# One main stage instead of mixer and feed-forward stages, early weight splits, and a per-power wait for GpSimd

## The chip, the cores and the metric

The kernel runs on one core of one Trainium2 chip. The metric is the device time of one execution in microseconds (us), lower is better, as the median of several runs. One further execution was taken by the hardware profiler; all rows of the trace come from it.

## What is computed

The input x (8, 256, 64, 2) and parameters give one transformer-like layer over 8 x 256 = 2048 tokens of width E = 512, in float32:

```
h = token mixer: K = 2 Re( sum_n Ct[h,n] * V[h,n,l] ),  V = exp(log(dA) * l), l < 512
h = layernorm(h + mamba2(h))      # 64 heads of 64, state 128, chunks of 64
h = layernorm(h + ffn(h))         # silu(h Wg) * (h Wu), hidden 2048, then Wd
```

The mamba2 block projects h to a gate (4096), a hidden part (4096), B and C (128 each) and a step dt per head; it runs a causal convolution of 4 taps over the hidden part, B and C, a masked product with decays inside each chunk, multiplies by silu(gate), scales by the root of the mean square over 4096 columns (an RMS norm), and projects back to 512. The RMS scale is one number per token, so the kernel applies it after the last projection.

## The kernel before, in words

Five engines each run their own program and meet at semaphores. The program is cut into four blocks (stages), and at the end of a block all engines wait for each other.

**Token stage** (`phase_token`, L92). V holds the powers 0 to 31 of dA, and Q holds C*B times the powers 32, 64, ... up to 480, for 128 of the 256 channels in each half of the partitions. VectorE squares dA eight times (loop of L327 to L334: L329, L330 and L333, each with both inputs in SBUF; the semaphore `s_pw` counts the powers, nine in all, POW = 9). It then grows V from the first five powers (L336 to L349), which ScalarE has copied to PSUM. GpSimd grows Q in five calls of `more` (L243), six instructions each: the call with m = 5 needs power 5 alone, then come m = 6, 7 and twice 8. Before all of them it waits at L238 for all nine powers. ScalarE negates a part of Q (L218) after GpSimd, waits for V (`s_v`, L219), spreads Q (L212, L214), and VectorE (L359) and GpSimd (L270) form products for 16 groups, whose sums TensorE takes with `Vs`, a copy of V that SyncE's queue makes in SBUF (L189, 64 DMAs).

**Decays** (`phase_decays`, L425). Projections of dt, B and C, the softplus and the exponentials of the decays, the convolution `conv(n)` of B and C on VectorE (L566, two SBUF inputs, three taps), the chunk products G. ScalarE's `take(n)` (L515, L516) moves projections out of PSUM. GpSimd only clears `acc` (L613). SyncE loads the mixer's first weight tile into `stage` (L490).

**Mixer** (`phase_mixer`, L660). The hidden and gate columns are 32 tiles j of 128 (NJ = 32), the tokens four blocks tb of 512 (NT = 4). A unit k is one (j, tb); 128 units, eight in a row for a pair of tiles. All fp32 products are done as three fp32r products of rounded and remainder parts (`split_matmuls`, L414: whi*hhi, whi*hlo, wlo*hhi over four blocks of 128 rows, 12 matmuls). A weight tile is loaded into `stage`, rounded by ScalarE into `whi` (L794) and its remainder taken by GpSimd into `wlo` (L912), three slots each. For tile 0 VectorE takes the remainder (L841), at the start of the stage; tile 1 is loaded (L764) only after that, and is split in unit 0. In unit k TensorE does: project(k, 0) into `ph[k % 2]` (L950); the transposes of hs (L956); project(k, 1) into `pg` (L960); the chunk product Y of unit k-1 into `trY` (L968); and two output products `po` of an earlier pair (L981), 12 matmuls. VectorE does, in this order: Z of unit k-1 (scan, L863), Hdt (L867), the convolution of unit k (L878), y of unit k-1 (L892, L896), one `accumulate` into acc (L849), the remainder of y (L902), another accumulate. ScalarE: the square of y (L803), cv (L810), hs (L828), the gate (L830), y rounded (L834). GpSimd: M (L923) after Z, and the sum of squares sqa (L929).

**Norm and feed-forward** (`phase_norm_ffn`, L995). First TensorE sums sqa over the partitions for all 16 token tiles (L1148, 32 matmuls of 2 columns), VectorE and ScalarE turn the sums into the RMS scales (`inverse_root`, L988 to L992). `old(n)` (L1134, 8 matmuls of 128 columns) adds the high and low parts of h back into a PSUM bank; `residual(n)` (L1311, L1313) scales acc, adds h and takes statistics; `variance` and `scales` give the layer norm of four tiles; `scaled(n)` (L1210, ScalarE) applies it; `back(n)` (L1143) transposes; `new(n)` (L1216, ScalarE) and `low(n)` (L1317, VectorE) write the high and low parts for the next matmuls. The feed-forward loop has 64 units (16 hidden tiles, 4 token blocks): `f_pg`, `f_pu` (12 matmuls each) and two output products `f_po` (12 together). The first projection needs low(0) to low(3). In the first six units ("windows") the norms of the other three token blocks run beside the projections. At the end come the last norm and the stores.

Of the kernel before, what the change touches and what calls it, by code (L numbers as in the profile page):

```python
# [21 lines left out]
F32 = mybir.dt.float32  # L22
# [4 lines left out]
P = 128  # L27
# [64 lines left out]
def phase_token(nc, d, g):  # L92

    with ExitStack() as ctx:
# [141 lines left out]
        def _(pool):  # L236
            tt = nc.gpsimd.tensor_tensor
            pool.wait_ge(s_pw, POW)  # L238
# [186 lines left out]
def phase_decays(nc, d, g):  # L425

    with ExitStack() as ctx:
# [45 lines left out]
        s_acc = sem("dc_acc")  # L473
        A_READY = 7
# [10 lines left out]
        def _(sp):  # L485
# [4 lines left out]
            sp.dma_start(g.stage[:, 0:2 * E + NPAR], d["w_mix"][0]).then_inc(s_stage, 16)  # L490
            sp.wait_ge(s_d, PACKED)
# [6 lines left out]
            sp.wait_ge(s_stage, 16)  # L498

        @block.scalar  # L500
        def _(act):
# [16 lines left out]

            take(0)
# [4 lines left out]
            take(2)  # L524
            act.wait_ge(s_d, 1)
# [85 lines left out]
        @block.gpsimd  # L611
        def _(pool):
            nc.gpsimd.memset(g.acc[:], 0.0).then_inc(s_acc, 1)  # L613

# [45 lines left out]
def phase_mixer(nc, d, g):  # L660

    with ExitStack() as ctx:
# [6 lines left out]
        def bank(name):  # L670
# [6 lines left out]
        whi = sb("whi", [P, WSLOTS, 2 * E], F32R)  # L677
        wlo = sb("wlo", [P, WSLOTS, 2 * E], F32R)
        par = sb("par_j", [P, 4, NPAR])
# [50 lines left out]

        def split_at(k):

            if k % PAIR == 3:
                return k // PAIR * 2 + 2
            if k % PAIR == PAIR - 1:
                return k // PAIR * 2 + 3
            return NJ

        @block.sync
        def _(sp):  # L740
# [20 lines left out]
            sp.wait_ge(s["whi"], 1)  # L761
            sp.wait_ge(s["wlo"], 1)
            sp.wait_ge(s["par"], 1)
            load_w(1)  # L764
            for k in range(UNITS):
# [4 lines left out]
                if pair + 1 < PAIRS:  # L770
                    if r in (1, 5):
                        j = 2 * pair + (2 if r == 1 else 3)
                        sp.wait_ge(s["whi"], j)
                        sp.wait_ge(s["wlo"], j)
                        sp.wait_ge(s["par"], j)
                        load_w(j)
# [7 lines left out]
            sp.wait_ge(s["whi"], NJ)  # L784
            sp.wait_ge(s["wlo"], NJ)
            sp.wait_ge(s["par"], NJ)
            sp.dma_start(wst[:, 0:2 * E], d["w_ffn"][0]).then_inc(s["w"], 16)
            sp.wait_ge(s["w"], 16 * NJ)

        @block.scalar  # L790
        def _(act):
            def split_w(j):
                wait(act, s["w"], j * 16)
                nc.scalar.activation(whi[:, j % WSLOTS], wst[:, 0:2 * E], ACT.Copy).then_inc(s["whi"], 1)  # L794
                nc.scalar.activation(par[:, j % 4], wst[:, 2 * E:], ACT.Copy).then_inc(s["par"], 1)

            split_w(0)
            for k in range(UNITS + 2):
                v, u = k - 1, k - 2
                if there(u):  # L800
                    act.wait_ge(s["ylo"], u + 1)
                    wait(act, s["sqa"], u)
                    nc.scalar.activation(sq[:], y[:], ACT.Square).then_inc(s["sq"], 1)  # L803
                if there(k):
# [4 lines left out]
                    act.wait_ge(s["par"], j + 1)  # L809
                    nc.scalar.activation(flat(cv[:]), ph[k % 2][:], ACT.Identity, bias=par[:, j % 4, 4:5],  # L810
                                         scale=par[:, j % 4, 3:4]).then_inc(s["cv0"], 1)
                    if k == 0:
                        split_w(1)
# [4 lines left out]
                    if k % PAIR < 2:  # L818
# [3 lines left out]
                        act.wait_ge(s["par"], 2 * pair + tile + 1)  # L822
# [7 lines left out]
                    nc.scalar.activation(sg[:, k % 2, :], pg[:], ACT.Silu).then_inc(s["sg"], 1)  # L830
                if there(v):
# [3 lines left out]

        @block.vector
        def _(dve):
            tt = nc.vector.tensor_tensor
            stt = nc.vector.scalar_tensor_tensor
            dve.wait_ge(s["whi"], 1)  # L840
            tt(wlo[:, 0], wst[:, 0:2 * E], whi[:, 0].bitcast(F32), ALU.subtract).then_inc(s["wlo"], 1)  # L841
            dve.wait_ge(s["eye"], 16)
            nc.vector.tensor_copy(one[:, 1:, :], one[:, 0:1, :].to_broadcast([P, 2 * CP - 1, CHUNK])).then_inc(s["init"], 1)
            dve.wait_ge(s["init"], 1)

            def accumulate(odd, at, n, m):
                dve.wait_ge(s["po"], at + 1)
                wait(dve, s["acc"], at - 15)
                tt(g.acc[:, n, :], g.acc[:, n, :], po[m % 2][:], ALU.add).then_inc(s["acc"], 1)  # L849

            for k in range(UNITS + 3):
                v = k - 1
                sums = products(k)
                if there(v):
                    j, tb = unit(v)
                    scales = dtz[:, j // 2 % 2, j % 2, :, tb, :]
                    dve.wait_ge(s["dtz"], 32 * (j // 2) + 32)
                    wait(dve, s["Z"], v)
                    nc.vector.tensor_copy(one[:, :, 0], scales[:, 1]).then_inc(s["one"], 1)
                    dve.wait_ge(s[f"dec{v % 2}"], 32 * (v // 2) + 32)  # L860
                    wait(dve, s["M"], v)
                    dve.wait_ge(s["one"], v + 1)
                    nc.vector.tensor_tensor_scan(Z[:].rearrange("p h c l -> p (h c l)"), dec[:, v % 2, :],  # L863
                                                 one[:].rearrange("p n l -> p (n l)"), 0.0, ALU.mult, ALU.add).then_inc(s["Z"], 1)
                    dve.wait_ge(s["tr"], v + 1)
                    wait(dve, s["Y"], v - 1)
                    tt(Hdt[:, v % 2], tr.rearrange("p (c h d) -> p c h d", c=CP, h=2),  # L867
                       scales[:, 0].rearrange("p (h c) -> p c h", h=2).unsqueeze(3).to_broadcast([P, CP, 2, HD]),
                       ALU.mult).then_inc(s["Hdt"], 1)
                if there(k):  # L870
                    j = unit(k)[0]
                    dve.wait_ge(s["cv0"], k + 1)
                    projected = ph[k % 2][:].rearrange("p (c h) -> p c h", c=2)
                    for tap in range(3):
                        late = 3 - tap
                        if tap:
                            dve.wait_ge(s["conv"], 3 * k + tap)
                        stt(cv[:, :, late:], projected[:, :, 0:H - late], par[:, j % 4, tap:tap + 1], cv[:, :, late:],  # L878
                            ALU.mult, ALU.add).then_inc(s["conv"], 1)
                    if k % PAIR < 2:  # L880
                        pair, tile = k // PAIR, k % PAIR
                        dve.wait_ge(s["wohi"], 2 * pair + tile + 1)
                        stt(wolo[pair % 2][:, tile], wost[:, tile], par[:, j % 4, 5:6], wohi[pair % 2][:, tile].bitcast(F32),
                            ALU.mult, ALU.subtract).then_inc(s["wolo"], 1)
                if there(v):
                    j = unit(v)[0]
                    dve.wait_ge(s["Y"], v + 1)
# [9 lines left out]
                for one_sum in sums[0:1]:  # L897
                    accumulate(*one_sum)
# [582 lines left out]
```

## Time and profile before

| | us |
|---|---|
| median of 3 runs | 2007.88 (2007.56 to 2008.83) |
| the profiled execution | 2006.75 |
| its span in the trace | 2004.9 |

| engine | busy us | share of the span |
|---|---|---|
| PE (TensorE matmuls) | 1883.9 | 94% |
| DVE (VectorE) | 1371.6 | 68% |
| ACT (ScalarE) | 690.4 | 34% |
| POOL (GpSimd) | 534.0 | 27% |

Times in the trace are from the start of the span. A row of the timeline gives start, duration, engine, line, operation, output<-inputs and shapes, how many instructions are merged in it, and in brackets how long the engine was idle before and what ended that. PEclk is the granted TensorE clock as a share of the full one.

### The profile page before, as it was taken

The page shows a single profiled execution, that of the slowest core. Times are in us where ns is not written, and L with a number is a line of the kernel's source. Part 1 is how long each engine was busy: PE and PEld are TensorE (multiplying, and loading weights), DVE is VectorE, ACT ScalarE, POOL GpSimd, SP SyncE. Part 2 cuts the span into 40 slices and gives each one's busy share as a digit, 9 for nine tenths or more (in the row PEclk, how much of TensorE's full clock was granted, in tenths as well). Part 3 has the DMA queues.
Part 4 walks back from the last instruction along what each step waited for, and adds up shares of the span by engine and source line. Part 5 has one row for each costly group of instructions (what it writes and reads, how often), then busy time and mean ns, then how long its engine had stood idle before and what let it go on. Part 6 is the DMA issues. An engine that isn't in the chain of part 4 may idle for free. (4 is left out here: it accounts for less than half of the span.)

```text
span 2004.9 us, 34147 instructions
## 1 busy us (share of the span) xinstructions
PE 1883.9 (94%) x13044; PEld 1520.7 (76%) x13044; DVE 1371.6 (68%) x2192; ACT 690.4 (34%) x1116; POOL 534.0 (27%) x371
## 2 busy tenths in 40 slices
PE   0677999999999999999999999999889999999998
PEld 0455778887888788878878887887768888888886
DVE  8857888888888888888788888887553333333335
ACT  1755333333333333333333333333342212121114
POOL 5751332333333333332333233332100000000000
PEclk9998999999999999999999999999689999999999
DMA  1512111111111111211111211200100001000102
GB/s 42 138 46 81 52 53 48 50 53 49 51 50 43 60 50 38 66 50 38 60 55 38 60 50 43 61 27 32 33 21 22 22 22 32 21 22 22 32 1 84
DMA packets 52016, 91.08 MB, mean 45 GB/s; under 512 B 15760, under 2 KB 16656, under 8 KB 51728
## 3 DMA queue, kind: packets, MB, share of 16 engines
q1 hardware_dynamic: 51856, 88.90, 14.7%
q8 instruction: 106, 1.74, 0.4%
q14 instruction: 54, 0.44, 0.1%
HBM read 74.72 MB, written 5.77 MB: 40 GB/s over the span
## 5 line engine op out<-in xcount | busy, mean ns | idle before, releaser
L923 POOL TENSOR_TENSOR M<-Z,G 128x512 f32<-128x512 f32 x128 | 164.4, 1285 | 817.6 <-DVE Z L863 817.6
L878 DVE SCALAR_TENSOR_TENSOR cv<-ph,par_j,cv 128x506 f32<-128x506 f32 (+2 forms) x384 | 285.4, 743 | 14.2 <-ACT cv L810 5.1
L1324 DVE TENSOR_TENSOR f_y<-f_sg,f_pu 128x512 f32<-128x512 f32 x64 | 44.0, 687 | 275.7 <-PE f_pu L420 275.7
L420 PE MATMUL pg<-hhi,whi 128*128 128x512 f32 x512 | 212.8, 416 | 0.0
L420 PE MATMUL ph<-hhi,whi 128*128 128x512 f32 x512 | 201.3, 393 | 6.1 <-DVE wlo L841 3.7
L420 PE MATMUL pg<-hhi,wlo 128*128 128x512 f32 x512 | 201.3, 393 | 0.0
L420 PE MATMUL ph<-hhi,wlo 128*128 128x512 f32 x512 | 200.9, 392 | 0.0
L420 PE MATMUL ph<-hlo,whi 128*128 128x512 f32 x512 | 200.4, 391 | 0.0
L420 PE MATMUL pg<-hlo,whi 128*128 128x512 f32 x512 | 199.8, 390 | 0.0
L810 ACT ACTIVATE cv<-ph,par_j 128x512 f32<-128x512 f32 x128 | 99.7, 779 | 255.8 <-PE ph L420 255.8
L828 ACT ACTIVATE hs<-cv 128x512 f32<-128x512 f32 x128 | 80.8, 631 | 281.0 <-DVE cv L878 280.9
L849 DVE TENSOR_TENSOR acc<-acc,po 128x512 f32<-128x512 f32 x256 | 173.5, 678 | 5.0 <-PE po L981 5.0
L867 DVE TENSOR_TENSOR Hdt<-trY,dtz_j 128x512 f32<-128x512 f32 x128 | 88.5, 691 | 127.9 <-PE trY L956 127.9
L863 DVE TENSOR_TENSOR_SCAN Z<-dec,one 128x512 f32<-128x512 f32 x128 | 156.8, 1225 | 16.9
L929 POOL TENSOR_TENSOR sqa<-sqa,sq 128x512 f32<-128x512 f32 x128 | 165.6, 1294 | 4.9 <-ACT sq L803 4.9
L981 PE MATMUL po<-wohi,ys 128*128 128x512 f32 x512 | 166.9, 407 | 0.0
L981 PE MATMUL po<-w2hi,ys 128*128 128x512 f32 x512 | 166.8, 407 | 0.0
L1115 POOL TENSOR_TENSOR f_wlo<-stage,f_whi 128x1024 fp32r<-128x1024 f32 x16 | 38.3, 2393 | 473.6 <-ACT f_whi L1202 473.6
L892 DVE SCALAR_TENSOR_TENSOR y<-hs,par_j,trY 128x256 f32<-128x256 f32 x256 | 112.5, 485 | 50.9 <-PE trY L968 50.9
L834 ACT ACTIVATE ys<-y 128x512 fp32r<-128x512 f32 x128 | 76.6, 599 | 144.3 <-DVE y L896 144.3
L1334 DVE TENSOR_TENSOR acc<-acc,f_po 128x512 f32<-128x512 f32 x128 | 87.8, 686 | 47.3 <-PE f_po L1194 44.4
L1221 ACT ACTIVATE f_sg<-f_pg 128x512 f32<-128x512 f32 x64 | 38.2, 597 | 233.3 <-PE f_pg L420 233.2
(218 smaller groups left out, 4043.8 us busy)
## 6 DMA issues: line engine op xcount, KB each, us to landing
dec<-decay SPq DMA_DIRECT2D x256, 128.0 KB, 2.9
stage<-in_w_mix SPq DMA_DIRECT2D x32, 516.0 KB, 4.2
Vs<-V SPq DMA_DIRECT2D x64, 128.0 KB, 2.3
wost<-in_w_out SPq DMA_DIRECT2D x16, 512.0 KB, 3.9
stage<-in_w_ffn SPq DMA_DIRECT2D x16, 512.0 KB, 3.5
f_wost<-in_w_down SPq DMA_DIRECT2D x8, 512.0 KB, 3.7
out<-acc SPq DMA_DIRECT2D x3, 1024.0 KB, 4.3
x<-in_x SPq DMA_DIRECT2D x1, 1024.0 KB, 4.9
```

The costliest lines, as they stand in the source:

```text
L420: mm = nc.tensor.matmul(out, w_of(w, k), h_of(h, k), start=(k == 0 and n == 0), stop=(k == KE - 1 and n == 2))
L810: nc.scalar.activation(flat(cv[:]), ph[k % 2][:], ACT.Identity, bias=par[:, j % 4, 4:5], scale=par[:, j % 4, 3:4]).then_inc(s["cv0"], 1)
L828: nc.scalar.activation(hs[:, k % 2, :], flat(cv[:]), ACT.Silu).then_inc(s["hs"], 1)
L849: tt(g.acc[:, n, :], g.acc[:, n, :], po[m % 2][:], ALU.add).then_inc(s["acc"], 1)
L863: nc.vector.tensor_tensor_scan(Z[:].rearrange("p h c l -> p (h c l)"), dec[:, v % 2, :], one[:].rearrange("p n l -> p (n l)"), 0.0, ALU.mu ...
L867: tt(Hdt[:, v % 2], tr.rearrange("p (c h d) -> p c h d", c=CP, h=2), scales[:, 0].rearrange("p (h c) -> p c h", h=2).unsqueeze(3).to_broad ...
L878: stt(cv[:, :, late:], projected[:, :, 0:H - late], par[:, j % 4, tap:tap + 1], cv[:, :, late:], ALU.mult, ALU.add).then_inc(s["conv"], 1)
L892: stt(half(y[:], q), half(hs[:, v % 2, :], q), par[:, j % 4, 6:7], trY[:, q, 0:CP * CHUNK].rearrange("p (c l) -> p c l", c=CP), ALU.mult, ...
L923: tt(M[:], Z[:], g.G[:, CP * tb:CP * tb + CP, :].unsqueeze(1).to_broadcast([P, 2, CP, CHUNK]), ALU.mult).then_inc(s["M"], 1)
L929: tt(g.sqa[:, tb, :], g.sqa[:, tb, :], sq[:], ALU.add).then_inc(s["sqa"], 1)
L981: mm = nc.tensor.matmul(po[m % 2][:], ys[a][:, (odd - 1 + tile) % 4, cols], b[pair % 2][:, tile, :], start=(tile == 0 and a == 0 and b is ...
L1334: tt(g.acc[:, n, :], g.acc[:, n, :], po[m % 2][:], ALU.add).then_inc(s["acc"], 1)
```

## The change

It has three parts. (1) GpSimd's `more` waits for the one power that it uses instead of all nine ahead of the first call. (2) In the decays stage ScalarE and GpSimd split the mixer's weight tiles 0 and 1, and SyncE loads tile 1 between them; the mixer then starts with both ready, and its own splits, loads and waits for the two tiles are gone (VectorE's L841 too). (3) The mixer and the norm/feed-forward stage are one block. The feed-forward part uses the mixer's buffers and PSUM banks. The sums of squares and the norm of the first token block are worked off inside the mixer's last units; the sums of squares of the other 12 tiles follow after the last unit. From unit 125 on, project(k, 0) uses one bank only, as `ph[1]` serves `old`.

```
@@ token stage, GpSimd
-            pool.wait_ge(s_pw, POW)
             pool.wait_ge(s_one, 1)
 ...
             def more(src, dst, m):
+                pool.wait_ge(s_pw, m + 1)
@@ decays, SyncE, after the load of tile 0
+            sp.wait_ge(s_whi, 2)
+            sp.wait_ge(s_wlo, 1)
+            sp.dma_start(g.stage[:, 0:2 * E + NPAR], d["w_mix"][1]).then_inc(s_stage, 16)
@@ decays, ScalarE: split_w(0) stands before take(0), split_w(1) after take(2)
+            def split_w(j):
+                act.wait_ge(s_stage, 16 * j + 16)
+                nc.scalar.activation(g.whi[j][:], g.stage[:, 0:2 * E], ACT.Copy).then_inc(s_whi, 1)
+                nc.scalar.activation(g.par[:, j], g.stage[:, 2 * E:2 * E + NPAR], ACT.Copy).then_inc(s_whi, 1)
@@ decays, GpSimd, after the memset of acc
+            for j in range(2):
+                pool.wait_ge(s_whi, 2 * j + 2)
+                nc.gpsimd.tensor_tensor(g.wlo[j][:], g.stage[:, 0:2 * E], g.whi[j][:].bitcast(F32), ALU.subtract)...
@@ main stage (phase_mixer and phase_norm_ffn become phase_main)
+        turn = lambda n: ph[1 if n < CP or n % 2 == 0 else 0]
+        NORM_AT = UNITS - 4
+        def input_bank(k):
+            return ph[k % 2 if k < NORM_AT else 0]
@@ SyncE, in the loop
+                if k == UNITS - 6:   # first feed-forward weights, then w_down[0]
@@ TensorE, in the loop over the units
-                    wait(pe, s["conv"], 3 * k - 3)
+                    wait(pe, s["conv"], 3 * k if k > NORM_AT else 3 * k - 3)
...             (after the transposes)
+                if k in (NORM_AT + 2, NORM_AT + 3):
+                    old(1 if k == NORM_AT + 2 else 3)
+                if k == UNITS:
+                    old(4)
+                    old(5)
...             (after project(k, 1))
+                    if k == NORM_AT + 1:
+                        old(0)
...             (after Y)
+                if k == NORM_AT + 2:
+                    old(2)
...             (after the output products)
+                if k == NORM_AT:
+                    square_sums(0, range(CP))
+                if k == UNITS + 1:
+                    back(0)
+                    back(1)
+            pe.wait_ge(s["y"], 3 * UNITS - 1)
+            square_sums(1, range(CP, TT))
+            back(2)
+            back(3)
+            old(6)
+            old(7)
@@ TensorE, feed-forward loop: one more wait before each group
+                    pe.wait_ge(s["sg"], UNITS)        # before f_pg
+                    pe.wait_ge(f["rms"], 2)           # before f_pu
+                    pe.wait_ge(s["acc"], CP * PAIRS * NT)   # before each f_po
@@ VectorE, in the loop over the units
+                if k == NORM_AT + 1:        # after Hdt
+                    rms_scale(0, FIRST_TB)
+                if k == UNITS:
+                    norm_scales(mid, 0)
...             (after the convolution)
+                if k in (NORM_AT + 2, NORM_AT + 3):
+                    residual(1 if k == NORM_AT + 2 else 3)
...             (at the end of the unit)
+                if k == NORM_AT:
+                    mean_square(0, FIRST_TB)
+                if k in (NORM_AT + 1, NORM_AT + 2):
+                    residual(0 if k == NORM_AT + 1 else 2)
+                if k == NORM_AT + 3:
+                    variance(mid, 0)
+            low(0); mean_square(1, OTHER_TBS); low(1); rms_scale(1, OTHER_TBS)
+            residual(4); low(2); residual(5); low(3); residual(6); residual(7)
@@ ScalarE, in the loop over the units
+                if k == NORM_AT + 1:
+                    take_rms(0, FIRST_TB)
+                if k == UNITS:
+                    take_root(mid, 0)
+                    for n in range(CP):
+                        scaled(mid, n, "n")
...             (before y is rounded)
+                if k == NORM_AT:
+                    f_split_w(0)
```

## Rows read from the trace of the kernel before

**Rows 1.** Windows: us, busy of PE, PEld, DVE, ACT, POOL; PEclk; DMA share; GB/s
```profile
180.39:200.93 20.54, 15.65 (x84) 12.10 (x85) 10.83 (x13) 6.55 (x11) 5.43 (x3) 0.83 0.40 121
...
193.80:196.30 2.50, 2.50 (x7) 1.93 (x6) 0.60 (x1) 0.00 (x0) 1.28 (x1) 0.51 0.12 45
1389.67:1399.18 9.51, 9.51 (x73) 7.59 (x72) 7.60 (x13) 3.09 (x5) 2.53 (x2) 1.00 0.00 0
1399.18:1441.44 42.26, 33.99 (x185) 30.49 (x183) 25.71 (x55) 10.79 (x17) 8.49 (x5) 0.66 0.12 37
1441.44:1515.31 73.87, 64.94 (x304) 52.97 (x304) 36.57 (x83) 31.21 (x47) 2.41 (x1) 0.90 0.05 15
```

**Rows 2.** Timeline, token stage: powers, growth of Q and V, first products
```profile
17.37 0.29 DVE L333 TENSOR_TENSOR tok_pow<-tok_w 128x128 f32<-128x128 f32 x1
...
20.71 0.53 POOL L250 TENSOR_TENSOR Q<-Q,tok_pow 128x128 f32<-128x128 f32 x1 [20.26 <-DVE tok_pow L333]
...
50.56 0.06 DVE L350 MEMSET tok_w<- 128x1 f32 x1
...
52.11 1.52 POOL L256 TENSOR_TENSOR Q<-Q,T 128x512 f32<-128x512 f32 x1
...
56.17 12.53 DVE L359 TENSOR_TENSOR T<-x,tok_qp 128x1024 f32<-128x1024 f32 x11 [5.56 <-ACT tok_qp L212]
```

**Rows 3.** Timeline: GpSimd beside VectorE, decays and mixer start
```profile
124.99 6.94 POOL L613 MEMSET acc<- 128x8192 f32 x1 [1.44 <-POOLq L94]
...
128.87 3.11 DVE L556 TENSOR_SCALAR dc_A<-dc_A 128x64 f32<-128x64 f32 x1 [3.38 <-ACT dc_A L503]
...
190.09 2.35 POOL L912 TENSOR_TENSOR wlo<-stage,whi 128x1024 fp32r<-128x1024 f32 x1 [7.89 <-ACT whi L794]
```

**Rows 4.** Line L883 alone: duration in ns, min/median/max, first and last start
```profile
L883 DVE SCALAR_TENSOR_TENSOR w2lo<-wost,par_j,w2hi x16: 741/742/2330, 190.7 to 1262.5; 128x512 fp32r<-128x512 f32 x16
```

**Rows 5.** Timeline, decays: ScalarE and VectorE where the second split goes
```profile
148.56 1.06 ACT L526 ACTIVATE dc_ex<-dc_un 128x1024 f32<-128x1024 f32 x1
150.34 0.69 DVE L573 TENSOR_SCALAR dc_un<-dc_ex 128x1024 f32<-128x1024 f32 x1
...
165.87 0.66 DVE L597 TENSOR_SCALAR packed<-dc_z,msk 128x512 f32<-128x512 f32 x1 [0.93 <-ACT dc_z L538]
```

**Rows 6.** Timeline: start of the mixer; below it, landing of the load L757
```profile
180.39 0.35 SPq L757 DMA_DIRECT2D one<-in_eye  x1
...
182.87 0.47 PE L420 MATMUL ph<-hhi,whi 128*128 128x512 f32 x1 [3.68 <-DVE wlo L841]
...
192.58 0.47 PE L420 MATMUL ph<-hhi,whi 128*128 128x512 f32 x1 [2.41 <-POOL wlo L912]
...
DMA to landing us min/median/max: 1.6/1.6/1.6
```

**Rows 7.** Timeline: last units of the mixer and first norm work
```profile
1388.30 0.62 PE L981 MATMUL po<-wohi,ys 128*128 128x512 f32 x2
...
1403.03 1.13 PE L968 MATMUL trY<-M,Hdt 64*64 64x64 f32 x32 [3.25 <-POOL M L923]
...
1414.89 0.69 DVE L849 TENSOR_TENSOR acc<-acc,po 128x512 f32<-128x512 f32 x1 [0.67 <-PE po L981]
...
1422.06 0.75 DVE L1311 SCALAR_TENSOR_TENSOR acc<-acc,nm_rrs,nm_h 128x512 f32<-128x512 f32 x1 [0.18 <-PE nm_h L1134]
1422.85 0.69 DVE L1313 BATCH_NORM_STATS2 nm_st<-acc 128x6 f32<-128x512 f32 x1
```

**Rows 8.** The chain that ended last: start us, us, what
```profile
1416.05 4.10 PE f_po L1148 x32
...
1441.44 5.38 PE f_pg L420 x12
1447.69 2.73 PE f_pu L420 x12
1450.43 1.73 PE nm_h L1134 x16
```

More of the change, by code:

```diff
@@ L821, in _ @@
                         wait(act, s["po"], PAIR * 2 * (pair - 1))
-                        act.wait_ge(s["par"], 2 * pair + tile + 1)
+                        wait(act, s["par"], 2 * pair + tile - 1)
                         nc.scalar.activation(wohi[pair % 2][:, tile], wost[:, tile], ACT.Copy,
@@ L834, in _ @@
                     nc.scalar.activation(ys[0][:, v % 4], y[:], ACT.Copy).then_inc(s["yhi"], 1)
[L836 to L887, printed above, removed]
-                    wait(dve, s["yhi"], v)
-                    wait(dve, s["sq"], v)
-                    wait(dve, s["ylo"], v)
-                    for q in range(2):
-                        stt(half(y[:], q), half(hs[:, v % 2, :], q), par[:, j % 4, 6:7],
-                            trY[:, q, 0:CP * CHUNK].rearrange("p (c l) -> p c l", c=CP), ALU.mult, ALU.add).then_inc(s["y"], 1)
-                    dve.wait_ge(s["sg"], v + 1)
-                    dve.wait_ge(s["y"], 3 * v + 2)
-                    tt(y[:], y[:], sg[:, v % 2, :], ALU.mult).then_inc(s["y"], 1)
-                for one_sum in sums[0:1]:
-                    accumulate(*one_sum)
-                if there(v):
-                    dve.wait_ge(s["yhi"], v + 1)
-                    wait(dve, s["po"], CP * ((v - 4) // 2 + 1))
-                    tt(ys[1][:, v % 4], y[:], ys[0][:, v % 4].bitcast(F32), ALU.subtract).then_inc(s["ylo"], 1)
-                for one_sum in sums[1:2]:
-                    accumulate(*one_sum)
@@ L1341, in _, with mean_square @@
-            dve.wait_ge(s["pv"], 1)
-            ts(rvar[:], pv[:, :, 0], 1.0 / INTER, EPS, ALU.mult, ALU.add).then_inc(s["rms"], 1)
-            dve.wait_ge(s["rms"], 1)
-            dve.wait_ge(s["rroot"], 1)
-            inverse_root(nc.vector, after, rrs[:], rvar[:], rroot[:], rinv[:])
-            for n in range(4):
-                residual(n)
-            variance(mid, 0)
-            scales(mid, 0)
-            for n in range(4):
-                residual(n + 4)
-                low(n)
+            def mean_square(part, at):
+                dve.wait_ge(f["pv"], part + 1)
+                ts(rvar[:, at], pv[part][:, :, 0], 1.0 / INTER, EPS, ALU.mult, ALU.add).then_inc(f["rms"], 1)
@@ L1353, in _ @@
+            low(0)
+            mean_square(1, OTHER_TBS)
+            low(1)
+            rms_scale(1, OTHER_TBS)
+            residual(4)
+            low(2)
+            residual(5)
+            low(3)
+            residual(6)
+            residual(7)
             variance(mid, 1)
-            scales(mid, 1)
+            norm_scales(mid, 1)
             for k in range(FUNITS + 2):
@@ L1362, in _ @@
                     low(n + 1)
-                if there(k):
+                if f_there(k):
                     multiply(k)
-                sums = products(k)
+                sums = f_products(k)
                 for x in sums[0:1]:
-                    accumulate(*x)
-                if there(k):
+                    f_accumulate(*x)
+                if f_there(k):
                     low_y(k)
@@ L1397, in _ @@
                     variance(last, complete(k))
-            scales(last, NT - 1)
+            norm_scales(last, NT - 1)
             dve.wait_ge(last.s_rs, NT)
@@ L1420, in build @@
         g.G = shared(ctx, "G", [P, TT, CHUNK])
+        g.whi = [shared(ctx, f"whi{i}", [P, 2 * E], F32R) for i in range(2)]
+        g.wlo = [shared(ctx, f"wlo{i}", [P, 2 * E], F32R) for i in range(2)]
+        g.par = shared(ctx, "par_j", [P, 4, NPAR])
         phase_decays(nc, d, g)
         g.sqa = shared(ctx, "sqa", [P, NT, TBW])
[L1423 to L1424 removed]
+        phase_main(nc, d, g, out)
 def kernel(**inputs):
```

729 lines of the change are left out of this document (381 added, 348 removed).

## The prediction

> **What bounds the kernel now.** I read the windows first, cut at the seams of the stages, then the timeline around each seam, then the chain of waits. In a late mixer unit (9.51 us) TensorE is busy for all of it at the full clock, while VectorE is busy 7.60 us [rows 1]: the long stretches are bound by TensorE, and the change leaves them alone. What can be won lies at the seams. From the end of unit 127's projections (1399.18) to the first feed-forward projection (1441.44) TensorE has 33.99 us of work in 42.26 us, at a mean clock of 0.66, and in the 73.87 us behind it the clock is 0.90 [rows 1]. At the mixer's start it waits 3.68 us and then 2.41 us [rows 6], and the clock is at half speed afterwards (0.51, that is 1.2 GHz, from 193.80 to 196.30) [rows 1].
>
> **Part 1, GpSimd's growth of Q.** Power 5 is written at 17.37 + 0.29 = 17.66, but GpSimd starts at 20.71, 0.09 after the ninth power; it ends at 52.11 + 1.52 = 53.63 [rows 2]. With a wait for each power it can start at 17.75, so 2.96 earlier, and end at 50.67. V is ready at 50.56 [rows 2], so ScalarE's spreading of Q and VectorE's first product (56.17) would come 2.96 earlier, and the stage is paced by VectorE's products from there. SyncE's copies of V still start at 50.56; they are just in time. That is the upper end, 2.95.
>
> The lower end comes from the port. L883 takes 742 ns in the median and 2330 once, at 190.7, and that once a GpSimd subtraction runs from 190.09 to 192.44 [rows 3, 4]; L556, 64 columns, takes 3.11 us and ends as GpSimd's memset does (131.93) [rows 3]. So a VectorE instruction of this kind stands still while GpSimd's runs. Before, GpSimd started only after the powers; now its first six instructions (about half a us each, 0.53 [rows 2]) fall among the nine in which VectorE makes powers 6 to 8, all with two SBUF inputs. If each waits for the other in turn, the ninth power is some six GpSimd instructions of 0.5 us and two of the second call, about 0.8 by their double width, later: up to 4.7. V then ends at 55.3, and the products, which start 1.3 us after the later of V's end and Q's negation (56.17 against 53.63 + 1.2), start at 56.6: 0.45 later than before. I take half of the delay, 2.4, since half of each small instruction should be overhead that needs no port: V at 53.0, products at 54.3 to 54.7. **Gain 1.5**, ends -0.5 and 2.95.
>
> The Trainium skill ("SBUF — State Buffer", Who interferes with whom) says that a VectorE instruction with two SBUF inputs contends with a GpSimd one that reads SBUF and that the first to issue holds the pair for its whole length. Rows 3 and 4 agree for one long instruction; by the rule taken in full the term would be its lower end, by its absence the upper.
>
> **Part 2, splits in the decays.** On ScalarE the first split comes when it waits for projections and costs nothing; if that cover were gone it would be 1.25. The second stands ahead of L526. A copy of 1024 columns is 1.06 [rows 5] and the parameters 0.2, so L526 ends at 150.9 instead of 149.62, and L573 moves from 150.34 to 150.9. Behind that split GpSimd takes its 2.35 us [rows 3] from about 150.3 (VectorE's last tap holds the port until then) to 152.65, and L573 is a TENSOR_SCALAR like L556, followed by two-input instructions: it starts at 152.5, 2.15 late. VectorE has no gap behind it until L597 with 0.93 [rows 5], which takes that much back. **Loss 1.2**, ends 0 (no conflict: 0.5 late, inside the 0.93) and 1.7. SyncE waits for the first split before loading tile 1, and its next store is due only 20 us later. GpSimd's first subtraction ends as VectorE's first tap starts.
>
> **Part 3a, mixer start.** The wait for L841 goes. What is late next is the small load L757, issued at 180.39 and landed 1.6 later, at 182.0 [rows 6]: TensorE starts 0.8 earlier. Then unit 1 needs no load, split or remainder: its first matmul follows unit 0's last (190.17 before) instead of 192.58, which saves 2.41 [rows 6], and without that idle the half-speed stretch behind it (7 matmuls in 2.50 us instead of 1.6, and part of the next) goes too, 1.7. Hdt and Z of unit 0 are ready, as L883 no longer stands still. Unit 2 starts 4.1 + 0.8 earlier than its 200.93. **Gain 4.9**; the lower end 4.1 if L757 lands no earlier than needed now, the upper 6.5 if the clock stays up at the start as well (0.83 over 20.54 us is 3.5 us of lost time [rows 1], 1.7 of it counted).
>
> **Part 3b, the seam of mixer and feed-forward.** All from S = 1399.18, where unit 128 starts before.
> 1. TensorE work put into units 124 to 127: eight matmuls of the sums of squares, 4.10/32 = 0.128 each, 1.0; four old() of 1.73/16 x 8 = 0.87 at full clock [rows 8], 3.5. S moves by 4.5.
> 2. VectorE gets four residuals (0.75 + 0.69 [rows 7]), an RMS scale (1.2) and a variance (0.6): 7.7 us, against 4 x 1.91 idle [rows 1] plus the 4.5. It fits, but late: VectorE ends each unit some 2 to 3 us behind, and old(2) waits for residual(1) for 0.85. Convolution still ends 3 us before the next projection needs the single bank. GpSimd's split in unit 124 fills idle time.
> 3. In unit 128, Z comes 2 later, so Y starts at S + 4.9 (before S + 3.85 [rows 7]); old(4) and old(5) fill the first 1.7. TensorE idles 2.7 and I expect the half clock as before.
> 4. ScalarE works off four scaled() (3.0) before it rounds the last y; with that and two back() the last accumulate ends at S + 18.6, against 1414.89 + 0.69, S + 16.4 [rows 7].
> 5. Behind it: 24 matmuls of sums of squares, 3.1, whose result comes 2.6 after the last accumulate; low(1), RMS scale 1.2, residual(4), low(2), residual(5), low(3) and TensorE's old(7): 8.9 to the first projection, at S + 27.5. Before, this took 25.86 and ended at S + 42.26 [rows 1].
> Gain 42.26 - 27.5 - 4.5 - 0.85 = 9.4. In the windows the norm of the second block is ready 4.7 after the first projection (two residuals of 1.44, variance and scales stand between) instead of 2.0, which moves f_pu (1447.69 [rows 8]) by 0.9; the rest runs as before. **Gain 8.5.** Lower end 4, if each of units 125 to 127 loses another 1.5; upper end 12, if the clock is full at the first projection (5.38 against 2.73 [rows 8]) and unit 128.
>
> The feed-forward loop gets 256 more waits on TensorE (64 + 64 + 128). I cost them at nothing: between two output products stand five waits, and the group at 1388.30 starts 0.23 after the matmul ahead of it, as inside a group [rows 7].
>
> **Sum**: 1.5 - 1.2 + 4.9 + 8.5 = 13.7. The profiled execution took 2006.75 (span 2004.9), so 1993.05; the median shown stands 1.1 above it, so 1994.2.
>
> **Rivals.**
> (a) The port serialises fully. For it: L883 and L556 were held for the whole of GpSimd's instruction. Against: those were single long ones. Part 1 is then -0.5, part 2 -1.7, the sum 11.2: 1996.7. In a sentence of its own: it is the Trainium skill's rule above, taken literally. Chance 0.20.
> (b) The seams close better: no conflict, full clock. Against it: the clock fell after idles of 2.4 to 3.3 us at both seams. Sum about 20: 1988. Chance 0.13.
> (c) VectorE becomes the bound of the last units: with Hdt, a scale, the convolution and a residual in a row in front of y, each unit from 125 to 128 runs at its pace and part 3b is 3. Sum 8: 2000. Chance 0.13.
> (d) Slower than before: the 256 waits are not hidden. Against it: 1388.30 above. It decides from 13.7/256 = 54 ns each; at 70 ns they cost 18 and the time is 2012. Chance 0.04.
> (e) The head start of Q is worth nothing because the copies of V become the last: part 1 is 0, 1995.7; inside the range of the forecast.
> The forecast has 0.50.
>
> **Numbers.** 0.2% is 4.0 us, about what a measurement can tell from no change. All bounds at their worst give 5.9 us of gain, 2002; at their best 21.4, 1986.5. For 8 in 10 I take 1988.5 to 2000. Faster 0.93, same 0.03, slower 0.04.
>
> **What would show it.** Right: GpSimd's first L250 near 17.8 and its small instructions stretched or VectorE's L329 to L333 behind them over 1 us a round; V ending near 53; L573 near 152.5; the first mixer matmul at about 0.8 us less from the block's start, no gap before unit 1; the first feed-forward projection some 27 us after unit 128's start, and units 125 to 127 near 10.4 to 11.2 us. Wrong: units of 12 us and more there, f_pg groups starting over 2.72 apart in the steady loop, a gap at unit 1, or a last accumulate well behind S + 19.

## The result and the profile after

The changed kernel takes 2001.84 us (median of 8 runs, 1997.61 to 2003.15) against 2007.82 for the kernel before beside it (2006.69 to 2009.14): ratio 0.9966, 95% interval 0.9955 to 0.9976. It is faster, but by 6.0 us where 13.7 were forecast, and it lies above the range of the prediction. The profiled execution took 1999.61 us (span 1997.8). It lies 2.2 under the median of its runs, that of the kernel before 1.1 under its own, so the traces differ by 7.1 where the medians differ by 6.0.

The starts of equal pieces of work in the two traces give a balance by stages: how far the changed kernel is ahead of the kernel before. A seam is a place where two stages meet.

| piece of work | before | after | ahead | change of it |
|---|---|---|---|---|
| decays start (GpSimd's memset) | 124.99 | 123.25 | 1.74 | +1.74 |
| main stage starts | 180.39 | 180.47 | -0.08 | -1.82 |
| unit 2 projects | 200.93 | 194.49 | 6.44 | +6.52 |
| unit 124 projects | 1361.13 | 1358.93 | 2.20 | -4.24 |
| feed-forward unit 6 projects | 1515.31 | 1502.02 | 13.29 | +11.09 |
| end of the span | 2004.9 | 1997.8 | 7.1 | -6.2 |

The two minus signs of -4.24 and -6.2 stand in the steady loops, where the prediction expected nothing. The other four rows, the seams, together gave 17.5.

**Token stage and decays** of the changed kernel (timeline; start, length, both in us). These lines answer to [rows 2, 3, 5]:

```profile
17.76 0.68 POOL L250 TENSOR_TENSOR Q<-Q,tok_pow 128x128 f32<-128x128 f32 x1 [17.32 <-DVE tok_pow L333]
17.99 0.60 DVE L330 SCALAR_TENSOR_TENSOR tok_pow<-tok_pow 128x128 f32<-128x128 f32 x1
...
22.34 0.76 DVE L333 TENSOR_TENSOR tok_pow<-tok_w 128x128 f32<-128x128 f32 x1
...
49.70 1.51 POOL L256 TENSOR_TENSOR Q<-Q,T 128x512 f32<-128x512 f32 x1
...
53.01 0.06 DVE L350 MEMSET tok_w<- 128x1 f32 x1
...
54.42 1.22 DVE L359 TENSOR_TENSOR T<-x,tok_qp 128x1024 f32<-128x1024 f32 x1 [1.35 <-ACT tok_qp L212]
...
146.54 1.06 ACT L525 ACTIVATE whi<-stage 128x1024 fp32r<-128x1024 f32 x1
147.58 1.06 ACT L537 ACTIVATE dc_ex<-dc_un 128x1024 f32<-128x1024 f32 x1
147.77 2.89 POOL L627 TENSOR_TENSOR wlo<-stage,whi 128x1024 fp32r<-128x1024 f32 x1 [7.78 <-ACT par_j L526]
148.68 2.53 DVE L584 TENSOR_SCALAR dc_un<-dc_ex 128x1024 f32<-128x1024 f32 x1 [0.27 <-ACT dc_ex L537]
...
165.87 1.25 DVE L608 TENSOR_SCALAR packed<-dc_z,msk 128x512 f32<-128x512 f32 x2 [0.73 <-ACT dc_z L549]
```

GpSimd's growth starts at 17.76 instead of 20.71, its small instructions and VectorE's take turns (0.60 for L330, 0.28 while GpSimd is silent at 17.00), and V ends at 53.01 instead of 50.56. In the decays L584 takes 2.53 us instead of 0.69 and ends 0.55 after GpSimd's subtraction does (150.66).

**Main stage**, its start, units 124 to 127, unit 128 up to the first feed-forward projection, and the windows behind it (columns as in [rows 1]):

```profile
180.47:194.49 14.02, 12.22 (x85) 9.88 (x85) 8.18 (x13) 4.53 (x8) 3.10 (x2) 1.00 0.38 110
1401.45:1427.45 26.00, 21.57 (x146) 18.57 (x144) 18.84 (x41) 9.53 (x15) 6.17 (x4) 0.85 0.07 21
1427.45:1502.02 74.57, 64.67 (x306) 51.85 (x306) 38.71 (x87) 31.22 (x47) 2.40 (x1) 0.91 0.05 15
...
1358.93:1369.25 10.32, 10.32 (x82) 8.44 (x80) 8.41 (x14) 4.49 (x7) 4.40 (x3) 1.00 0.07 27
1369.25:1379.71 10.46, 10.46 (x82) 8.76 (x82) 8.03 (x18) 5.41 (x8) 3.05 (x3) 1.00 0.07 27
1379.71:1391.04 11.33, 11.33 (x89) 9.42 (x88) 10.30 (x17) 3.09 (x5) 2.55 (x2) 1.00 0.20 70
1391.04:1401.45 10.41, 10.41 (x81) 8.48 (x80) 9.86 (x17) 3.09 (x5) 2.55 (x2) 1.00 0.01 2
```

The start of the stage now runs at the full clock (1.00 against 0.83 in [rows 1]). From the start of unit 128 to the first feed-forward projection it is 26.00 us, where it was 42.26.

**The steady loops.** In the kernel before every feed-forward unit behind unit 6 takes 8.16 us. In the changed kernel they differ in length; the first matmuls of units 28 to 31, in turn of hidden tiles 6 (third slot) and 7 (timeline of TensorE):

```profile
1684.06 0.40 PE L420 MATMUL pg<-hhi,whi 128*128 128x512 f32 x1
...
1692.39 0.39 PE L420 MATMUL pg<-hhi,whi 128*128 128x512 f32 x1
...
1700.56 0.40 PE L420 MATMUL pg<-hhi,whi 128*128 128x512 f32 x1
...
1708.90 0.39 PE L420 MATMUL pg<-hhi,whi 128*128 128x512 f32 x1
```

Between them lie 8.33, 8.17 and 8.34 us, with TensorE busy all the time at a granted clock of 1.00.
|---|---|---|---|---|---|---|
| hhi, hlo (streamed); w2hi, w2lo (streamed in po) | 128 | 128 | 128 | 128 | 128 | 128 |
| weight slots 0, 1 | 128 | 128 | 128 | 128 | 0 | 160, 192 |
| weight slot 2 | 128 | **0** | 128 | 128 | 0 | 224 |
| ys in the mixer | **0** | **0** | 128 | 128 | 128 | 128 |
| ys in the feed-forward | 128 | **0** | 128 | 128 | 0 | 128 |
| wohi1 in the feed-forward (streamed in po) | 128 | 0 | 128 | 128 | 0 | 128 |

The change makes `par_j`, 128 bytes wide, a shared tensor ahead of the third slot; before, it lay behind all three. So I took as theory that a product is slower when its stationary and its streamed operand start at different addresses modulo 256. Rivals: the 256 added waits of TensorE, and the long single stage itself.

### The profile page after: what moved, and what is told of

Same layout as the page of the kernel before. It is cut to its first block, busy times and chain, and to the rows that moved or that the text cites. A ratio compares the mean times of both kernels' runs of the same rounds, so it can differ in the third digit from the quotient of the medians.

```text
span 1997.8 us, 34425 instructions
## 1 busy us (share of the span) xinstructions
PE 1883.5 (94%) x13044; PEld 1511.7 (76%) x13044; DVE 1375.3 (69%) x2197; ACT 693.0 (35%) x1119; POOL 537.8 (27%) x372
## 4 chain that ended last, share of the span: by engine, by line
PE 88%; DVE 2%; issue 1%; ACT 0%; POOL 0%; DMA 0%; ACTq 0%; DVEq 0%; POOLq 0%
PE pg L420 26%; PE po L1375 19%; PE ph L420 17%; PE trY L420 9%; PE po L1427 9%; PE trY L1360 4%; PE trY L1341 3%; PE ph L1303 1%; DVE nm_st L1079 0%; DVE acc L1077 0%; PE y L1314 0%; POOL M L1266 0%; ACT acc L923 0%; DVE hlo L1083 0%; PE trY L1322 0%
## 5 line engine op out<-in xcount | busy, mean ns | idle before, releaser
L420 PE MATMUL pg<-hhi,whi 128*128 128x512 f32 x768 | 314.4, 409 | 3.9 <-DVE hlo L1083 3.9
L420 PE MATMUL pg<-hhi,wlo 128*128 128x512 f32 x768 | 302.8, 394 | 0.0
L420 PE MATMUL pg<-hlo,whi 128*128 128x512 f32 x768 | 301.6, 393 | 0.0
L1091 DVE TENSOR_TENSOR dec<-sg,trY 128x512 f32<-128x512 f32 x64 | 44.0, 688 | 278.8 <-PE trY L420 278.8
L420 PEld LDWEIGHTS pg<-hhi,wlo 128*128 128x128 f32 x768 | 144.8, 189 | 33.8
L420 PEld LDWEIGHTS pg<-hhi,whi 128*128 128x128 f32 x768 | 145.2, 189 | 32.1 <-DVE hlo L1083 5.2
L420 PEld LDWEIGHTS pg<-hlo,whi 128*128 128x128 f32 x768 | 145.5, 189 | 28.1
L1255 POOL TENSOR_TENSOR wlo<-stage,whi 128x1024 fp32r<-128x1024 f32 x16 | 38.4, 2401 | 467.8 <-ACT whi L915 467.8
```

The lines of the kernel that those rows point to most:

```text
L420: mm = nc.tensor.matmul(out, w_of(w, k), h_of(h, k), start=(k == 0 and n == 0), stop=(k == KE - 1 and n == 2))
```

## The experiments

**e1 and e2: padding alone.** `e2` has 32 columns in place of 96.

```diff
         g.par = shared(ctx, "par_j", [P, 4, NPAR])
+        shared(ctx, "pad", [P, 96])
```

> The changed kernel with 384 unused bytes of SBUF behind par_j, so that the third slot of the weights (whi2, wlo2) and the rows ys of the output products lie at the same address modulo 512 bytes as the rows hhi, hlo and w2hi that stream against them; nothing else is changed. Theory (address: a product is slow when its stationary and its moving operand start 128 bytes apart modulo 256): the drift goes. Mixer units with slot 2 fall from 9.59 to 9.51 us, feed-forward units all to 8.16 (from up to 8.37); 4.2 us come back in the mixer and 6.2 in the feed-forward, and the w2hi products of the mixer give 0.03 x 64 = 1.9 more, which the kernel before loses too: some 12 us less than the changed kernel, 1987 to 1991 us, ratio to before 0.990 to 0.992, and the scatter of the runs shrinks to that of before. Rival 1 (the 256 added waits of TensorE): unchanged, 1998 to 2003, ratio 0.9966. Rival 2 (one long stage: fetch of instructions or queues): unchanged too.

> As e1, but with 128 unused bytes instead of 384: slot 2 and ys lie 256 bytes away from the streamed rows modulo 512. If the distance counts modulo 256, this is as fast as e1 (1987 to 1991 us). If it counts modulo 512, slot 2 stays slow and this stays at 1998 to 2003 us. Rivals 1 and 2: 1998 to 2003 us.

Measured: e1 1988.39 us (ratio 0.9908, interval 0.9894 to 0.9921), e2 1988.86 (0.9913, 0.9899 to 0.9926). Groups by line and tile of e1, 1530 to 1950 us (count, then busy us and mean ns of one), and, below, the groups of output products in the changed kernel:

```profile
L420 PE MATMUL pg<-hlo,whi 128*128 128x512 f32 x208 | 81.0, 389 | 0.0
...
L420 PE MATMUL trY<-hhi,whi 128*128 128x512 f32 x207 | 80.6, 389 | 0.0
...
L1427 PE MATMUL po<-wohi,ys 128*128 128x512 f32 x216 | 66.6, 389 | 0.0
L1427 PE MATMUL po<-w2hi,ys 128*128 128x512 f32 x192 | 59.2, 389 | 0.0
```

```profile
L1427 PE MATMUL po<-wohi,ys 128*128 128x512 f32 x208 | 64.2, 390 | 0.0
L1427 PE MATMUL po<-w2hi,ys 128*128 128x512 f32 x200 | 62.8, 395 | 0.0
```

In e1 every feed-forward unit behind unit 6 is back at 8.16 and every mixer unit from unit 4 on at 9.51, the w2hi ones too. From feed-forward unit 6 (1496.83) to the end of its span (1986.5) it takes 489.7 us, the kernel before 489.6, the changed kernel 495.8. The waits and the long stage are all still there, so they cost nothing in the steady loops, and both rivals fall. e1 and e2 differ by 256 bytes in the places of slot 2 and `ys` and are equally fast, so the distance counts modulo 256. The expected shrinking of the scatter did not come: e1's runs lie between 1984.58 and 1988.65, those of before in the same job between 2004.27 and 2009.36.

**e3: the cost put into the kernel before,** which has none of the change in it.

```diff
+        shared(ctx, "pad", [P, 32])
         g.sqa = shared(ctx, "sqa", [P, NT, TBW])
```

> The kernel before with 128 unused bytes ahead of sqa, so that all three slots of the weights lie 128 bytes off the rows hhi and hlo, in the mixer and in the feed-forward. No wait, instruction or stage of the change is in it. Address theory: every unit now pays what only slot 2 paid in the changed kernel: 128 units x 0.08 = 10 us in the mixer, 64 x 0.16 = 10 us in the feed-forward, 32 x 0.07 = 2 for its w2hi products: slower by some 20 us (15 to 25), ratio 1.008 to 1.012. Rivals 1 and 2: 2007.8, ratio 1.000.

Measured 2025.54 us, ratio 1.0096 (1.0082 to 1.0110): 18.6 us lost to 128 unused bytes. Its groups, 1530 to 1950 us:

```profile
L420 PE MATMUL f_pg<-hhi,f_whi 128*128 128x512 f32 x202 | 79.8, 395 | 0.0
...
L1194 PE MATMUL f_po<-w2hi,f_ys 128*128 128x512 f32 x211 | 66.4, 395 | 0.0
L1194 PE MATMUL f_po<-f_wohi,f_ys 128*128 128x512 f32 x192 | 59.4, 391 | 0.0
```

Same stationary operand `f_ys` (at 0) in the last two lines: against w2hi (at 128) 395 ns, against f_wohi (at 0) 391. So it is the distance of the two and not the address of one. In every slow group measured here the streamed operand starts at 128. Mixer units are 9.59, feed-forward units 8.33 (output products against `f_wohi`) to 8.40 (against `w2hi`).

**e4: the share of it that the kernel before pays itself.**

```diff
         par = sb("par_j", [P, 4, NPAR])
+        sb("pad", [P, 96])
```

> The kernel before with 384 unused bytes behind par_j: the only operands of it that lie 128 bytes off, ys against w2hi in the mixer, come to the same address modulo 512. Address theory: the w2hi groups of the mixer fall from 2.89 to 2.86 us, 64 x 0.03 = 1.9 us less: 2005.9, ratio 0.9990. Rivals: 2007.8, ratio 1.000.

Measured 2003.62 us, ratio 0.9985 (0.9976 to 0.9994). Between unit 2 and unit 127 it gains 2.5 us on the kernel before; it had lost 0.5 ahead of that and gains 1.2 more at the seam, which the theory does not give.

**e9: other distances.** Unused columns set the slots 32, 64 and 96 bytes off.

```diff
+            shared(ctx, f"off{i}", [P, 8])
+            g.whi.append(shared(ctx, f"whi{i}", [P, 2 * E], F32R))
...
+        sb("off2", [P, 24])
         whi = [*g.whi, sb("whi2", [P, 2 * E], F32R)]
```

> e1 with the three weight slots 32, 64 and 96 bytes off the rows hhi and hlo (modulo 256) instead of 0; ys, wohi1 and w2hi stay at distance 0. Address theory A (any distance other than 0 modulo 256 is slow): gate and up groups of the feed-forward at 2.80 us in all three slots, units of 8.32, some 20 us more than e1, 2008. Theory B (only the distance of 128 is slow): all units stay at 8.16 and 9.51, 1988. Theory C (the price grows with the distance): the three slots differ.

Measured 2016.36 us (one run, beside 2007.43 for before). Groups of all three slots together, 1530 to 1950 us:

```profile
L420 PE MATMUL pg<-hhi,whi 128*128 128x512 f32 x203 | 80.4, 396 | 0.0
L420 PE MATMUL pg<-hlo,whi 128*128 128x512 f32 x203 | 80.2, 395 | 0.0
L420 PE MATMUL pg<-hhi,wlo 128*128 128x512 f32 x202 | 79.9, 396 | 0.0
```

The first matmuls of feed-forward units 22, 23, 24 and 25, whose weights lie 32, 64, 96 and 32 bytes off:

```profile
1647.85 0.39 PE L420 MATMUL pg<-hhi,whi 128*128 128x512 f32 x1
...
1656.17 0.40 PE L420 MATMUL pg<-hhi,whi 128*128 128x512 f32 x1
...
1664.52 0.39 PE L420 MATMUL pg<-hhi,whi 128*128 128x512 f32 x1
...
1672.89 0.39 PE L420 MATMUL pg<-hhi,whi 128*128 128x512 f32 x1
```

Theory A holds for the bulk of the price: the 12 matmuls of a feed-forward projection take 2.79 to 2.81 us in every slot, against 2.72 at distance 0, so 32 bytes already cost as much as 128. But the slots are not quite alike. Feed-forward units on them take 8.32, 8.35 and 8.37, mixer units 9.60, 9.63 and 9.65; about half of this small rest lies in the output products behind the projections, whose own operands are at distance 0. The slots differ, as theory C had it, but the price does not simply grow with the distance: at 128 bytes, in e3, the like units take 8.33 and 9.59. In all it came to 28 us more than e1, not 20: 14.2 between mixer units 2 and 124, 10.7 behind feed-forward unit 6, 2.9 at the seam between them and 0.3 ahead of unit 2.

**e5: part 1 undone.**

```diff
+            pool.wait_ge(s_pw, POW)
...
-                pool.wait_ge(s_pw, m + 1)
```

> e1 with part 1 undone: GpSimd again waits for all eight powers before it grows Q. Theory (part 1 as predicted): the token stage ends 1.7 us later, the first product of the decays stage stands at 125.0 instead of 123.3, and every later stage moves with it. Rival e (the head start is worthless): 123.3 stays.

```profile
20.97 0.54 POOL L250 TENSOR_TENSOR Q<-Q,tok_pow 128x128 f32<-128x128 f32 x1 [20.53 <-DVE tok_pow L333]
...
125.29 0.66 PE L420 MATMUL pd<-hhi,w2hi 128*64 128x512 f32 x1 [3.74 <-PEq L94]
```

Measured 1990.40 us (one run). The first product of the decays comes at 125.29 against 123.32 in e1: 1.97 us later. The token stage of e5 runs 0.26 behind that of the kernel before from GpSimd's start on (20.97 against 20.71 in [rows 2]), so part 1 is worth 1.7 to 2.0, and rival (e) falls.

**e6 and e7: where the second split goes.** In e6 both halves move behind `take(5)`; in e7 only GpSimd's.

```diff
             take(2)
-            split_w(1)
...
             take(5)
+            split_w(1)
```

```diff
                 pool.wait_ge(s_whi, 2 * j + 2)
+                if j == 1:
+                    pool.wait_ge(s_d, 4)
```

> e1 with the second split of the decays stage (ScalarE's copy and GpSimd's subtraction) moved behind take(5), where VectorE runs two-input instructions (L592 to L600) and ScalarE waits 3.6 us. Theory (port): the TENSOR_SCALAR at L584 falls back from 2.53 to 0.69 us, the products' wait ahead of the seventh projection from 2.6 to 2.2 or below, and the decays stage from 57.2 to some 55.4 us, so 1.8 us less than e1: about 1986.6, ratio 0.990. Rival (ScalarE's 1.3 us ahead of the exponential are the cost, not GpSimd): also 55.4 to 56, since both are moved; e7 tells them apart. Second rival (the stage is set by the products and the loss has another source): 57.2 stays.

> e1 with only GpSimd's second subtraction held back until VectorE has done L592 (the fourth link of the decays' chain); ScalarE's second copy stays where it is. Theory (port): L584 takes 0.69 us again and the stage loses 1.8 us. Rival (ScalarE's copy ahead of the exponential is the cost): L584 falls to 0.69, but it starts as late as in e1, and the stage falls by less than 0.7.

Measured: e6 1988.49 us, ratio 0.9907 (0.9892 to 0.9922), no gain on e1; e7 1987.84 in its one run. L584 is 0.69 again in both, as expected, and the stage hardly shrinks: 57.3 us in e7, 57.7 in e6 as in e1. That is the number of e7's rival, ScalarE's copy, but the rows show another cause: the stall has moved. e6, then e7 (timeline):

```profile
158.05 1.22 DVE L596 SCALAR_TENSOR_TENSOR dc_dt<-dc_xb,dc_ln 128x1024 f32<-128x1024 f32 x1
...
158.83 2.70 POOL L627 TENSOR_TENSOR wlo<-stage,whi 128x1024 fp32r<-128x1024 f32 x1 [17.91 <-ACT par_j L526]
159.31 3.30 DVE L600 SCALAR_TENSOR_TENSOR dc_a<-dc_dt,dc_A 128x1024 f32<-128x1024 f32 x1
```

```profile
156.65 1.22 DVE L594 TENSOR_TENSOR dc_ln<-dc_ln,dc_dt 128x1024 f32<-128x1024 f32 x1
156.76 3.37 POOL L629 TENSOR_TENSOR wlo<-stage,whi 128x1024 fp32r<-128x1024 f32 x1 [16.35 <-DVE dc_dt L592]
157.90 3.30 DVE L596 SCALAR_TENSOR_TENSOR dc_dt<-dc_xb,dc_ln 128x1024 f32<-128x1024 f32 x1
```

GpSimd's instruction issued beside a running VectorE one is stretched from 2.37 to 2.70 and 3.37 (it waits for that one's end), and the VectorE instruction behind it takes 3.30 instead of 1.23. I had moved the split to where VectorE runs instructions with two inputs in SBUF, as if they would be spared; the opposite is shown, and [rows 4] had shown it for L883. The Trainium skill ("SBUF — State Buffer", Who interferes with whom) says just this: whichever issues first holds the pair of ports for its whole length, and an instruction with two SBUF inputs needs it. These rows agree.

**e8: the merging undone** (part 3b), the rest as in e1. The mixer and the feed-forward are the two stages of the kernel before, the mixer with the shared slots (the first three lines against the changed kernel, the others against the kernel before):

```diff
-        phase_main(nc, d, g, out)
+        phase_mixer(nc, d, g)
+        phase_norm_ffn(nc, d, g, out)
...
-            split_w(0)
...
-            sp.wait_ge(s["w"], 16 * NJ)
+            sp.wait_ge(s["w"], 16 * (NJ - 1))
```

> Parts 1, 2 and 3a with the addresses of e1, but the mixer and the feed-forward as two stages as in the kernel before: part 3b alone is undone. Predicted for 3b was 8.5 us (4 to 12), the trace of e1 against that of before shows 11.3 between unit 123 and the sixth feed-forward unit. Theory (merging is worth what the traces show): e1 + 11 = 1999.5, ratio 0.996. With the predicted term: e1 + 8.5 = 1997, ratio 0.995. Rival (the merge costs as much in waits as it gives at the seam): e1's own 1988.4, ratio 0.991.

Measured 1999.70 us, ratio 0.9963 (0.9949 to 0.9978): by the ratios 0.0055 or 11.0 us more than e1, by the spans 11.4 (1997.9 against 1986.5). Of the 11.4, 1.1 stand ahead of unit 124, where both kernels do the same; from unit 124 to feed-forward unit 6 e8 takes 153.2 us and e1 142.8, so the merging is worth 10.4 there, and more than the predicted 8.5.

**e10: both splits where VectorE idles.** The second tile is loaded into the memory of `packed`; both splits stand in ScalarE's loop of L511 of the changed kernel, and VectorE waits for them before it writes `packed`.

```diff
+            sp.dma_start(second, d["w_mix"][1]).then_inc(s_next, 16)
...
                 nc.scalar.activation(xT[:, tb], pd[tb % 2][0:HEADS, :], ACT.Identity, bias=bias[:]).then_inc(s_xT, 1)
+                if tb in (1, 2):
+                    split_w(tb - 1)
...
+            dve.wait_ge(s_wlo, 2)
             for h2 in range(2):
```

> e1 with both splits of the decays stage behind ScalarE's second and third copy of the first products (L511), where VectorE has nothing to do for 10 us; the second tile's weights wait in the memory of packed, which is written much later. Theory (GpSimd's subtraction and VectorE's two-input instructions exclude each other, so wherever it stands beside VectorE's chain it costs its own length less what VectorE idles): no VectorE instruction is stretched any more (L584 0.69, L596 and L600 1.23), and the decays stage takes 55.4 us as in the kernel before instead of 57.3 to 57.7: some 2 us less than e1, about 1986.4, ratio 0.990. Rival (the clock of TensorE, which rose at another time in this stage, is the cause): 57.5 stays.

Measured 1985.77 us, ratio 0.9894 (0.9879 to 0.9909). Its interval overlaps that of e1; the traces tell them apart:

```profile
133.04 2.41 POOL L630 TENSOR_TENSOR wlo<-stage,whi 128x1024 fp32r<-128x1024 f32 x1 [2.87 <-ACT par_j L511]
135.80 2.39 POOL L630 TENSOR_TENSOR wlo<-packed,whi 128x1024 fp32r<-128x1024 f32 x1 [0.35 <-ACT par_j L511]
...
149.22 0.69 DVE L586 TENSOR_SCALAR dc_un<-dc_ex 128x1024 f32<-128x1024 f32 x1
...
158.07 1.23 DVE L598 SCALAR_TENSOR_TENSOR dc_dt<-dc_xb,dc_ln 128x1024 f32<-128x1024 f32 x1
159.32 1.22 DVE L602 SCALAR_TENSOR_TENSOR dc_a<-dc_dt,dc_A 128x1024 f32<-128x1024 f32 x1
```

Neither VectorE's nor GpSimd's instructions are stretched, and the stage takes 56.07 us (123.25 to 179.32), 1.6 less than in e1. The 0.7 that are left against the kernel before stand in the first 48 products, 13.42 us (123.29 to 136.71) against 12.80, at a lower clock.

**e11: e10 without a wait that neither kernel needs.** TensorE waits at the start of the main stage for identity rows that only VectorE reads.

```diff
-            pe.wait_ge(s["eye"], 16)
             pe.wait_ge(f["identr"], 1)
```

> e10 without TensorE's wait for the load of the identity rows at the start of the main stage (TensorE does not read them; VectorE keeps its own wait for them). The first projection waits 2.9 to 3.0 us for that landing in e1; without it the next wait is the one for ScalarE's copy of the identity, 0.3 us after the block's start. Theory: 2.3 to 2.6 us less at the start, unless VectorE, which needs the same rows ahead of the first convolution, then ends last: about 1984, ratio 0.989. Rival (VectorE's wait for the same landing takes its place): 1986, as e10.

```profile
180.66 0.35 SPq L850 DMA_DIRECT2D one<-in_eye  x1
...
181.05 0.50 PE L420 MATMUL ph<-hhi,whi 128*128 128x512 f32 x1 [1.59 <-ACT nm_ident L951]
```

Measured 1983.63 us, ratio 0.9883 (0.9866 to 0.9899). It has the lowest median of all and is below both kernels, but its interval overlaps that of e10, so the step from e10 rests on the traces. The first product stands 0.4 us behind the stage's start instead of 1.9, and counted from that start unit 6 comes 2.0 earlier than in e10 (49.64 against 51.63). In its profile the decays took 57.06 us all the same, because the last two projections there ran in part at a lower clock (the granted clock is the third column from the end; the changed kernel has the same 0.77 there, the kernel before and e10 the full clock). The same stretch of e11 and of e10:

```profile
156.25:163.60 7.35, 7.35 (x25) 5.91 (x26) 7.07 (x9) 2.17 (x3) 0.00 (x0) 0.77 0.00 0
```

```profile
156.62:162.36 5.74, 5.74 (x25) 4.77 (x26) 5.57 (x7) 2.17 (x3) 0.00 (x0) 1.00 0.01 3
```

## Why the prediction missed

**What failed** is the sentence "the long stretches are bound by TensorE, and the change leaves them alone", and with it the costing of the loops at nothing. They are bound by TensorE, but the change moved their operands in memory, and TensorE's own time for the same matmuls grew: 4.2 us in the mixer, 6.2 in the feed-forward. With -10.4 the sum of 13.7 would have been 3.3; what was measured is 7.1 since the seams gave 3.8 more than forecast. The prediction had named the sign to look for (groups over 2.72 apart in the steady loop), but tied it to rival (d), the waits. e1 keeps all 256 waits and runs at 8.16: they cost nothing, as forecast. No rival held the true mechanism.

**Part 1**, forecast 1.5, measured 1.74 (1.7 to 2.0 by e5). V ends at 53.01, forecast 53.0. The two engines take turns, with half of the delay that the full rule would give.

**Part 2**, forecast -1.2, measured -1.82, just past the bound of -1.7. The place and the size of the stall were right (L584 ends at 151.21; forecast 152.5 + 0.69, less the 1.5 of part 1). But in the changed kernel this is not what set the time. Its TensorE waits only 0.4 us longer ahead of the seventh projection (2.62 against 2.20); the last two projections then take 7.37 us for what took 5.75, at a granted clock of 0.77, and L608 (L597 before) still waits 0.73 for them. That the total came so near is in part luck. In e1 these projections ran at the full clock, and there L608 has no gap left:

```profile
165.83 1.24 DVE L608 TENSOR_SCALAR packed<-dc_z,msk 128x512 f32<-128x512 f32 x2
```

It starts 42.5 us behind the first product of the decays, where L597 started 40.8 behind it before; 0.5 of the difference lie in the first 48 products, at a lower clock. The stall with its gap taken off thus costs 1.2 in e1, as forecast. The last 0.6 of e1's 2.3 lie in the last chunk products of the stage, at a clock of 0.63 against 0.75. With the splits moved away, e10 gives back 1.6: 1.0 up to L608 and 0.6 behind it. Why the clock fell where it did is open.

**Part 3a**, forecast 4.9, measured 6.52, the upper bound of 6.5. Its condition was named: the clock stays up. In e1's profile it does not (0.81 from 181 to 190): there the main stage starts 0.60 behind the kernel before and unit 2 comes 4.6 ahead, so that part 3a is 5.2, and in e10's it is 4.8. So 1.3 or more of the 6.52 are the luck of one execution.

**Part 3b**, forecast 8.5, measured 11.1, inside 4 to 12; e8 against e1 gives 10.4. S moved by 4.47 (1399.18 to 1401.45, with 2.20 ahead of it), forecast 4.5 + 0.85. The first projection came 26.0 after it, forecast 27.5: the last accumulate ended at S + 17.8 (forecast 18.6) and the projection started 8.2 behind that (8.9). Half the clock was expected there; the granted clock of the stretch was 0.85, against 0.66 before. The rest of the stretch up to unit 6 lost 0.7, forecast 0.9. Units 125 to 127 took 10.46, 11.33 and 10.41, forecast 10.4 to 11.2. The chain of the seam was right, and its gain 2.6 larger than forecast.

## What to carry to other kernels

When a change adds, removes or reorders a tensor, work out where every operand of the hot products lands before and after, and, for products like these, keep the stationary and the streamed operand at the same address modulo 256; a table of 128 bytes put ahead of them cost this kernel more than half of what the rewrite had won. A subtraction on GpSimd belongs where VectorE has nothing to do: moving it along VectorE's chain moves the stall with it. And compare the steady period of each loop in the two traces first: a per cent there outweighs a seam.

## What the runs showed of the hardware

- A 128x512 product of rounded fp32 takes 0.227 us from start to start when both operands start at the same address modulo 256, and 0.233 to 0.234 at distances of 32, 64, 96 and 128 bytes (e9, e3), each time with the streamed operand at 128. A slot 256 bytes further on is as fast (e1 against e2). Other shapes and types were not tried. The Trainium skill ("SBUF — State Buffer", Who interferes with whom) lists TensorE's reads of the streamed operand and of the weights as independent ports; the measurement says that their addresses are not independent in time. What in the memory causes it is not shown.
- The price is not even. In the mixer of the changed kernel the two projections of a slow unit pay 0.07 and 0.01 us (up to 0.08 and 0.04 in e9), in the feed-forward 0.07 each; an aligned group behind a slow one sometimes pays 0.02 to 0.05; and `po` against w2hi costs 0.03 in the mixer but 0.07 in the feed-forward, with the same two tensors. This stays open.
- The clock at the same place of the same stage was 1.00 in one execution and 0.77 in another of nearly the same program (e10, e11); the same 25 matmuls took 5.74 and 7.35 us. Single profiles compare stages to some 1.5 us, steady loops far better.
